# Pair-wise bilinear interaction with a top MLP: the pairs inside a stage computed with the batch on the partitions, and a third block of partners in the second half

### What is the reference?

```python
e = stack([tbl_f[ids[:, f]] for f in range(40)], axis=1)     # 1024 x 40 x 64
viW = einsum('bpd,pde->bpe', e[:, i_idx, :], W)              # 780 pairs, i < j
z = einsum('bpe,bpe->bp', viW, e[:, j_idx, :])               # 1024 x 780
h = concatenate([z, dense_ctx], axis=1)                      # 1024 x 796
h = maximum(h @ W_top1 + b_top1, 0)                          # 512
h = maximum(h @ W_top2 + b_top2, 0)                          # 256
y = h @ W_top3                                               # 1024 x 1
```

### What was edited?

- The `own` unit of an odd stage k now takes the pairs (2k-2, 2k-1) and (2k, 2k+1) with the batch on the partitions: for each tile of the pass, two matmuls with 64 moving columns (weights from `w_sb`, the sample block stationary). VectorE multiplies by the rows of the two fellow fields, straight from `emb` or `staged`, in 128 columns per tile instead of 256; no `pick` sum follows. Its 2 pairs per tile are added up by ScalarE, GpSimd with VectorE, or VectorE, as for `rows`. It comes first in its stage.
- `staged` is a ring of pairs of stages: a pair's place comes free when both are transposed and the `own` product of the odd one is done.
- The first half's second block of partners starts at stage 15 instead of 14 (4 `rows` units become column-wise). The second half has a third block, fields 16 to 23, at stage 19 only (4 more `rows` units). For it the third pass keeps fields 16 to 23 in the `emb` tiles of the second pass, so their gathers wait until that pass's last product.
- Constants of the rehearsal and the shares of the three adding engines change; `QUOTA` has an extra row for the third pass ahead of stage 10, and the last 6 `rows` units instead of 3 are summed by VectorE.

```diff
+FIELD_AT = (0, 4, 0)
 GROUP = 32
-BLOCKS_FROM = ((4, 14), (4, 8))
-FEW = 2
+BLOCKS_FROM = ((4, 15), (4, 8, 19))
+FEW = 1
 RUN = 7
...
-LAST_BY_VECTOR = 3
+OWN_AT = 0.0
+LATE_STAGE = 10
+LAST_BY_VECTOR = 6
 LAST_ROWS_BY = 0.4
 LAG = 10
 MLP_PACE = 0.6
-GATHER_SLACK = 9000
-PACE = 1.1
+GATHER_SLACK = 16000
+PACE = 1.2
 QUOTA = ({"scalar": 0.86, "gpsimd": 0.00, "vector": 0.14},
          {"scalar": 0.72, "gpsimd": 0.28, "vector": 0.00},
+         {"scalar": 0.70, "gpsimd": 0.22, "vector": 0.08},
          {"scalar": 0.70, "gpsimd": 0.30, "vector": 0.00})
-BACKLOG = {"scalar": 22937, "gpsimd": 6112, "vector": 9662}
-HALVE_TWICE = 0.4
+BACKLOG = {"scalar": 22937, "gpsimd": 6112, "vector": 15459}
+HALVE_TWICE = 0.7
 def width_of(k, D):
-    return 2 * k * D + (2 * D if k % 2 else 0)
+    return 2 * k * D + (D if k % 2 else 0)
...
-        self.rows = len(self.combos) * 2 * self.width
+        self.own = len(self.combos) * 2 * self.width
+        self.rows = self.own + F // 2
...
-            if k % 2:
-                for g in range(2):
-                    self.block_of[k, k, g] = len(self.block_of)
...
+        for k in range(self.F // 2):
+            found[2 * k, 2 * k + 1] = (self.own + k) // P, (self.own + k) % P
         for (k, m, g), q in self.block_of.items():
...
-                if m < k:
-                    pair = 2 * m + h, 2 * k + g
-                elif g == h:
-                    pair = 2 * (k - 1 + g), 2 * (k - 1 + g) + 1
-                else:
-                    continue
-                found[pair] = self.row_tiles + t, GROUP * c + 2 * s + h
+                found[2 * m + h, 2 * k + g] = self.row_tiles + t, GROUP * c + 2 * s + h
         return found
...
                                                         W_COLUMNS, 2)
-        self.staged = [s for s, (_, k) in enumerate(self.stages) if 2 * k >= 16]
-        self.staged_at, self.staged_after = self.rings([self.tiles_of(self.stages[s][0]) for s in self.staged],
-                                                       STAGED_TILES, 1)
+        self.staged = [s for s, (_, k) in enumerate(self.stages) if 2 * k >= self.kept(self.stages[s][0])]
+        self.staged_at, self.staged_after = self.rings([2 * self.tiles_of(self.stages[s][0])
...
         return k - LOADS_AHEAD if p == 0 and k > LOADS_AHEAD else None
+    def kept(self, p):
+        layout = self.layout(p)
+        return layout.width * len(layout.blocks_from)
+    def third_ends(self):
+        return self.of_stage[(len(PASSES) - 1) * (self.F // 2) - 1][-1]
+    def place_of(self, p, k):
+        return self.staged_at[self.staged.index(p * (self.F // 2) + k) // 2] + k % 2 * self.tiles_of(p)
+    def staged_ends(self, s):
+        j = self.staged_after[self.staged.index(s) // 2]
+        if j is None:
+            return None
+        odd = self.staged[2 * j + 1]
+        return self.group_of[odd], max(u for u in self.of_stage[odd] if self.units[u].kind == "own")
     def half_of(self, p):
         return PASSES[p][0] // self.NB
...
                                blocks=[layout.block_of[k, j, g] for g in range(2) for j in ms]))
-        if k % 2:
-            others.append(Unit(p, k, "own", m0=k - 1, m1=k, wide=wide,
-                               blocks=[layout.block_of[k, k, g] for g in range(2)]))
         by = LAST_ROWS_BY if (p, k) == self.stages[-1] else 1.0
         at = [((j + 0.5) / len(rows) * by, 0, unit) for j, unit in enumerate(rows)]
         at += [((j + 0.5) / len(others), 1, unit) for j, unit in enumerate(others)]
+        if k % 2:
+            at.append((OWN_AT, 2, Unit(p, k, "own", tiles=tuple(range(*PASSES[p])))))
...
         return {"unit": ("product", n), "transpose": ("x_copy", n)}[kind]
+    def field_place(self, tile):
+        p = sum(tile >= t1 for _, t1 in PASSES)
...
-        ends = [q for q in range(p) if PASSES[q][0] < PASSES[p][1] - FIELD_TILES]
+        mine = {self.field_place(t) for t in range(*PASSES[p])}
+        ends = [q for q in range(p) if mine & {self.field_place(t) for t in range(*PASSES[q])}]
         return self.of_stage[(max(ends) + 1) * (self.F // 2) - 1][-1] if ends else None
...
+            if 16 <= f < self.kept(p):
+                return have(("product", self.third_ends()))
             if f < 16:
                 return self.field_ends(p) is None or have(("product", self.field_ends(p)))
-            j = self.staged_after[self.staged.index(s)]
-            return j is None or have(("transpose", self.group_of[self.staged[j]]))
+            ends = self.staged_ends(s)
+            return ends is None or have(("transpose", ends[0]), ("product", ends[1]))
         def gpsimd():
...
         def z_of(unit):
-            col = plan.layout(unit.p).combos.index((unit.k, unit.b)) * unit.pairs
-            return z[:, unit.tile % NB, col:col + unit.pairs]
+            t, layout = unit.tiles[0] % NB, plan.layout(unit.p)
+            if unit.kind == "own":
+                col = layout.own + unit.k - 1
+                return z[:, t:t + len(unit.tiles), col:col + 2].rearrange("p t g -> p g t")
+            col = layout.combos.index((unit.k, unit.b)) * unit.pairs
+            return z[:, t, col:col + unit.pairs].unsqueeze(1)
         def product_of(u):
             return prod[:, plan.slot_of[u], 0:units[u].cols]
         def field_of(tile):
-            return tile % FIELD_TILES
+            return plan.field_place(tile)
+        def block_of(p, b, tile):
+            if b < FIELDS // 8:
+                return emb[:, field_of(tile), b * BANK:(b + 1) * BANK]
+            t = tile - PASSES[p][0]
+            return emb[:, field_of(PASSES[1][0]) + t // 2, t % 2 * BANK:(t % 2 + 1) * BANK]
         def gathered_into(p, k, tile):
+            if 2 * k < plan.kept(p):
+                b, at = divmod(2 * k * D, BANK)
+                return block_of(p, b, tile)[:, at:at + 2 * D]
+            return staged[:, plan.place_of(p, k) + tile - PASSES[p][0], :]
+        def fellows_of(unit):
+            p, k, T = unit.p, unit.k, len(unit.tiles)
             if 2 * k < FIELDS:
-                return emb[:, field_of(tile), 2 * k * D:2 * (k + 1) * D]
-            return staged[:, plan.staged_at[plan.staged.index(p * (F // 2) + k)] + tile - PASSES[p][0], :]
+                at = field_of(unit.tiles[0])
+                return emb[:, at:at + T, (2 * k - 1) * D:(2 * k + 1) * D].rearrange("p t (g d) -> p g t d", g=2)
+            if 2 * k < plan.kept(p):
+                at = field_of(PASSES[1][0])
+                third = emb[:, at:at + T // 2, :].rearrange("p t (h c) -> p (t h) c", h=2)
+                c = (2 * k - 1 - FIELDS) * D
+                return third[:, :, c:c + 2 * D].rearrange("p t (g d) -> p g t d", g=2)
+            at = plan.place_of(p, k - 1)
+            halves = staged[:, at:at + 2 * T, :].rearrange("p t (h d) -> p (t h) d", h=2)
+            return halves[:, 1:4 * T - 1, :].rearrange("p (g x) d -> p g x d", g=2)[:, :, 0:2 * T - 1:2, :]
         def xt_of(p, k0, k1):
...
                     if f % 2 == 0 and t == PASSES[n][0]:
-                        if f >= FIELDS:
-                            j = plan.staged_after[plan.staged.index(s)]
-                            if j is not None:
-                                pool.wait_ge(x_transposed, plan.group_of[plan.staged[j]] + 1)
+                        if FIELDS <= f < plan.kept(n):
+                            if f == FIELDS:
+                                pool.wait_ge(prod_ready, plan.third_ends() + 1)
+                        elif f >= FIELDS:
+                            ends = plan.staged_ends(s)
+                            if f % 4 == 0 and ends is not None:
+                                pool.wait_ge(x_transposed, ends[0] + 1)
...
+                    if unit.kind == "own":
+                        T = len(unit.tiles)
+                        u_in = acc("unit", n)[:, :, 0:T * D].rearrange("p g (t d) -> p g t d", d=D)
+                        v = product_of(n).rearrange("p (g t d) -> p g t d", g=2, d=D)
+                        e = fellows_of(unit)
+                    elif unit.kind == "rows":
                         u_in = acc("unit", n)[:, :, :]
                         v = product_of(n).rearrange("p (g c) -> p g c", g=2)
-                        e = emb[:, field_of(unit.tile), unit.b * BANK:(unit.b + 1) * BANK]
+                        e = block_of(p, unit.b, unit.tiles[0])
                         e = e.unsqueeze(1).broadcast_to([P, 2, BANK])
-                    elif unit.kind == "own":
-                        u_in = acc("unit", n)[:, :, 0:wide]
-                        v = product_of(n).rearrange("p (g c) -> p g c", g=2)
-                        e = xt_of(p, unit.k - 1, unit.k + 1)
                     else:
                         M = unit.m1 - unit.m0
...
                         for g, rows in enumerate((top, low)):
                             last = pe.matmul(dst[:, g, :], xt_of(p, k, k + 1)[rows, 0, b0:b0 + P],
```

(81 more changed lines are left out.)

### What does the profiler show before the change?

The page is one execution under the profiler, slowest core; times in us unless marked ns, Lnnn a source line. Parts: engine busy times, 40 slices in busy tenths (PEclk is TensorE's granted clock), DMA queues, the critical chain, the costliest instruction groups (busy, mean ns, idle before and its releaser), DMA issues.

```text
span 616.7 us, 13794 instructions
## 1 busy us (share of the span) xinstructions
PE 588.9 (95%) x3748; PEld 288.6 (47%) x3748; DVE 500.0 (81%) x498; ACT 556.0 (90%) x4386; POOL 414.1 (67%) x434
## 2 busy tenths in 40 slices
PE   0779999999999999999999999998999999999998
PEld 0335555565556655655346434533343333333346
DVE  0368989999999899999884789986899999997721
ACT  1079999999999999999989999997899999999953
POOL 6777777777787788878787799886788861221000
PEclk9989999999999999999999999998999999999999
DMA  3342444338542444431522101225023302200000
GB/s 73 99 133 70 130 148 153 115 109 273 181 117 72 136 154 120 143 117 34 177 59 68 24 12 61 68 74 198 13 83 89 95 15 79 86 2 2 1 1 1
DMA packets 22719, 55.24 MB, mean 90 GB/s; under 512 B 7761, under 2 KB 9169, under 8 KB 20722
## 3 DMA queue, kind: packets, MB, share of 16 engines
q1 hardware_dynamic: 12402, 43.86, 21.4%
q0 software_dynamic: 10240, 10.51, 8.5%
HBM read 54.33 MB, written 0.00 MB: 88 GB/s over the span
## 4 chain that ended last, share of the span: by engine, by line
PE 77%; POOL 16%; issue 3%; DMA 2%; DVE 0%; ACT 0%; DVEq 0%; ACTq 0%
PE uacc L1034 25%; PE uacc L1024 23%; PE zacc L1047 15%; POOL prod L840 6%; POOL staged L829 6%; PE side L1072 4%; POOL emb L829 4%; PE side L1006 3%; PE uacc L1028 3%; PE uacc L1072 1%; PE uacc L1077 1%; DMA staged<-in_tbl,idx 1%; PE side L1077 1%; PE side L1063 1%; DMA emb<-in_tbl,idx 0%
## 5 line engine op out<-in xcount | busy, mean ns | idle before, releaser
L860 ACT ACTIVATE prod<-prod 128x64 f32<-128x64 f32 x2144 | 512.5, 248 | 2.6 <-DVE prod L929 2.6
L860 ACT ACTIVATION_READ_ACCUMULATOR prod<-prod 128x1 f32 x2144 | 418.0, 195 | 0.0
L929 DVE TENSOR_TENSOR prod<-uacc,xt 128x1024 f32<-128x1024 f32 (+1 forms) x220 | 243.1, 1120 | 49.4 <-PE uacc L1034 45.7
L929 DVE TENSOR_TENSOR prod<-uacc,emb 128x1024 f32<-128x1024 f32 x200 | 240.4, 1217 | 29.7 <-PE uacc L1024 28.7
L829 POOL DMA_INDIRECT staged<-in_tbl,idx x192 | 181.8, 947 | 52.8 <-issue 48.3
L1024 PE MATMUL uacc<-w_sb,xt 64*128 64x512 f32 x800 | 208.2, 610 | 1.3 <-ACT xt L851 0.9
L1034 PE MATMUL uacc<-xt,w_sb 64*128 64x256 f32 (+1 forms) x1128 | 193.0, 456 | 1.5 <-ACT xt L851 1.4
L829 POOL DMA_INDIRECT emb<-in_tbl,idx x128 | 121.1, 946 | 39.9 <-issue 36.3
L840 POOL TENSOR_TENSOR prod<-prod 128x512 f32<-128x512 f32 (+1 forms) x110 | 111.0, 1011 | 54.5 <-DVE prod L929 49.5
L1034 PEld LDWEIGHTS uacc<-xt,w_sb 64*128 64x128 f32 x1128 | 103.6, 189 | 80.5 <-issue 47.4
L1047 PE MATMUL zacc<-prod,pick 128*32 128x256 f32 (+1 forms) x1248 | 113.9, 447 | 1.8 <-DVE prod L929 1.8
(11 more groups left out here) (34 smaller groups left out, 92.7 us busy)
## 6 DMA issues: line engine op xcount, KB each, us to landing
w_sb<-in_weights SPq DMA_DIRECT2D x6, 1152.0 KB, 5.5
w_sb<-in_weights SPq DMA_DIRECT2D x6, 1024.0 KB, 4.9
w_sb<-in_weights SPq DMA_DIRECT2D x6, 896.0 KB, 5.0
w_sb<-in_weights SPq DMA_DIRECT2D x6, 768.0 KB, 4.3
w_sb<-in_weights SPq DMA_DIRECT2D x6, 640.0 KB, 4.1
w_sb<-in_weights SPq DMA_DIRECT2D x3, 1280.0 KB, 5.4
w_sb<-in_w SPq DMA_DIRECT2D x2, 1792.0 KB, 10.0
w_sb<-in_weights SPq DMA_DIRECT2D x6, 512.0 KB, 7.4
```

The costliest lines, as they stand in the source:

```text
L860: last = act.activation(pv[:, j * D:(j + 1) * D], pv[:, j * D:(j + 1) * D], ACT.Copy, accum_out=zv[:, j:j + 1])
L929: dve.tensor_tensor(v, u_in, e, ALU.mult).then_inc(prod_ready, 1)
```

### How fast was the old version?

| | |
|---|---|
| median of 3 runs | 616.11 us (615.77 to 617.57) |
| profiled execution, its own time | 618.68 us, span of its core 616.7 us |
| PE (matmul) busy | 588.9 us, 95% |
| ACT busy | 556.0 us, 90% |
| DVE busy | 500.0 us, 81% |
| POOL busy | 414.1 us, 67% |
| granted TensorE clock, mean | 0.992 of full speed |
| chain that ended last | PE 77%, POOL 16%, issue 3%, DMA 2% |

### Faster or slower?

Run time stayed within half a per cent, up by 0.33%.

The changed kernel takes 618.49 us (median of 20 runs, 617.73 to 622.77), the kernel before 617.45 us (615.61 to 618.35) beside it: a ratio of 1.0033, 95% interval 1.0022 to 1.0043, so 1 to 2 us slower (1.0 us by the medians, 2.0 us by the ratio). The profiled execution took 618.43 us at a span of 616.6 us.

A forecast was written before the change was run, and what follows sets the result against it. TensorE was taken as the bound: 35.6 us removed and 20 us added save 15 us; a third lost to ScalarE and another to the first 40 us leave 9 us, so 607 us, 8 times in 10 within 600 to 614 us.

The forecast's parts named there:

- TensorE bounds the kernel where the change acts: From 240 to 300 us TensorE is busy throughout, ScalarE 59.57 of 60 us; only less TensorE work wins time.
- the matmuls removed, those of the pairs inside the stages, are 24.2 us: Inside the stages: removing the column-wise units takes 24.2 us of matmuls from TensorE.
- the 160 new matmuls, of 64 columns, cost 20 us: Inside the stages: estimated from a 128-column transpose's 0.36 us, a tile's two take 0.25 us, 80 tiles 20 us.
- the sums of the units removed are 11.4 us: Inside the stages: the removed units' sums are a tenth of the 113.9 us of `pick` sums, 11.4 us.
- the 4.2 us on matmuls: Inside the stages: the saving from 24.2 us of matmuls removed against 20 us for the 160 new ones.
- the 15 us that TensorE was to save: Whole kernel: 35.6 us of matmuls and sums removed, 20 us of new matmuls added; moved blocks' sums cancel between halves.
- a third of TensorE's saving is lost to ScalarE: Of TensorE's 15 us a third is lost to ScalarE, which has no room in the first half.
- TensorE may wait for gathers in the third pass for 10 us twice more, which makes 620 us, as the slower way: Third pass: late gathers of fields 16 to 23 and the ring in pairs cause the waits; chance of slower 0.08.

### Why the prediction of 607 us was wrong

The forecast was 9 us less, within 600 to 614 us; the change made the kernel 0.33% slower (interval 0.22 to 0.43%), with medians of 618.49 us beside 617.45 us.

**Main cause.** The saved columns did not shorten the sums of TensorE (the second multiplication, with `pick`, that adds up the partitions of a column-wise product), because the new order makes more sums one by one. With 1144 records of matmuls for 1248 they should have taken 102.4 us at the old price per record and took 117.0 us; from one start to the next, 99.5 us were due and 110.7 us were taken. The change lets a sum begin when one is ready, not two (FEW = 1), and 25 sums of 512-column units stand alone, 3 before, all in the third pass. Such a sum takes 0.98 us, where two together take 1.00 us. With 11 of them moved to the next run of sums on TensorE, and every other engine's order kept, the kernel took 612.52 us, a ratio of 0.9917 to the kernel before in place of 1.0033. And FEW = 1 as the only edit made the kernel before 13 us slower, 630.24 us, with 12.6 us more of sums.

This holds for the third pass. With the 11 sums moved its sums took 40.7 us, which is the old price for its columns (40.9 us), and the third pass alone gave 8.1 us of units and sums (240.6 to 232.5 us). The first half has no lone sums of 512 columns and gave nothing, 257.6 us before and 258.1 us after: its sums fell by 0.6 us for 3.3 us due, in 64 runs for 52, and the rest grew by 1.1 us. No run tried that apart. So the lone sums account for some 6 to 7 of some 11 us between forecast and result.

The Trainium skill, in "TensorE: Matmul & The Clock Gate", section "Why this matters for your kernels", tells to place small outputs on distinct groups of 32 PSUM partitions, so that their matmuls run at once, and gives 2.38 times for three of them at 512 columns. The trace agrees in kind: four groups in 1.00 us, where two take 0.98 us, is 1.96 times the work in the same time.

**"TensorE bounds the kernel where the change acts".** Borne out in the third pass, where the lone sums were paid with the kernel's time. But it is no bound to be counted one to one. Leaving the 20 pairs out of the kernel before took 28.8 us from TensorE and 21 us from the time; the joined sums gave back 9.5 us on TensorE and 5.9 us of span, part of the difference at a granted clock of 0.83 from 420 to 430 us, 1.00 in the profile of the changed kernel. In the first half TensorE is busy for all of 240 to 300 us before and after, but ScalarE is nearly as full (238.4 of 240 us before and 237.2 us after, from 60 to 300 us), and no run separates them there.

**That the matmuls removed, those of the pairs inside the stages, are 24.2 us.** Too high. The busy time of a row reaches into the modelled tails of its matmuls, while the next kind has already begun. Start to start they took 21.0 us.

**That the 160 new matmuls, of 64 columns, cost 20 us.** Right: 20.1 us, 0.25 us for a tile's two. So on matmuls alone the change saves 0.9 us, not 4.2 us, though half of each old result was unused. At 64 columns the short moving side gives the advantage back.

**That the sums of the units removed are 11.4 us.** The columns were rightly counted, and this was the step that failed: the sum was priced by columns, and neither the changed constant nor the four groups entered it. This term and the 4.2 us on matmuls held all of the 15 us that TensorE was to save; measured start to start, sums went from 110.5 to 110.7 us and the matmuls of the pairs inside the stages from 21.0 to 20.1 us.

**That a third of TensorE's saving is lost to ScalarE.** Not shown as the forecast had it. ScalarE got 28 pairs fewer to add, 2116 for 2144, and VectorE's group of reductions went up from 34.6 to 46.7 us, which its halved products inside the stages made room for: its whole busy time went from 500.0 to 502.2 us. The size was near: of what left TensorE the time gained 0.62 with the joined sums and 0.73 without the 20 pairs. That ScalarE keeps the rest was not shown, so this is in part luck.

**That TensorE may wait for gathers in the third pass for 10 us twice more, which makes 620 us, as the slower way.** It did not: the one such wait in the chain is 5.83 us after and 5.71 us before. Nor does the sum come out, as 20 us on top of 607 us is 627 us; 620 us goes with a saving of all 15 us. The time went up by another way than the one named.

**What stays open.** Avoiding the lone sums by a new rehearsal did not help: with FEW = 2 alone the changed kernel took 618.23 us, with all constants of before 619.38 us, though the sums fell by 11.0 and 10.0 us. Units and transposes took 11.9 us more with FEW = 2. Of these, 6.9 us are pauses of TensorE after its first matmul (22.0 us in all, 15.1 us in the changed kernel), 4.4 us of them more waits for gathers into the ring `staged` and 2.0 us more waits for VectorE's products. And the granted clock was 0.83 from 205 to 215 us and 0.66 from 490 to 495 us, around such pauses, where it was 1.00 in the changed kernel; by these shares I estimate at most 3.4 us. Why the new order runs into these pauses was not isolated; each new rehearsal reorders all engines. Nor is the price of the new units in the time clean: without them the changed kernel took 607.69 us, 10.8 us less, while the kernel before gained 21 us without its own; but the two stand 11.7 us apart with no such unit in either, which is mostly the sums again (114.5 and 102.7 us start to start). What held the first half at 258 us is open too.

### What carries over to other kernels?

Price a matmul with 32 stationary columns by the groups that run beside it, not by its columns: here two groups alone cost 0.98 us, a full set of four 1.00 us. When a change comes with new scheduling constants, count the runs of each kind that they make, and their lengths, before taking a saving in columns as a saving in time. Read what a group costs from start to start on a full engine, since its busy time overlaps with its neighbours'.

### What did the hardware show that was not expected?

- A lone two-block sum of 512 columns takes 0.98 us, a run of two such units 1.00 us, of three 1.84 us.
- A unit next to a run of sums takes 0.95 us if it stands before the run and 0.96 us if it stands behind it, between other units 0.86 us: a switch costs 0.1 us in either direction. Runs of sums went from 85 to 110.
- Two float32 matmuls of 64 moving columns on the two halves of the rows take 0.25 us, where a pair with 512 columns takes 0.86 us: an eighth of the columns for 29% of the time. Stationary blocks are loaded anew for each; the loads of the 320 records were busy for 22.2 us.
